# First batch of a cross-attention and feed-forward block on one core: attention by token halves, merged key and value transfers

### What is the reference?

```python
def attn(q, k, v, mask):                     # q: layernorm(x), k = v = ctx_1024
    xq = q.reshape(b, s, 8, 4, 16)
    xk = k.reshape(b, t, 8, 16)
    xv = v.reshape(b, t, 8, 16)
    scores = jnp.einsum('bsgrd,btgd->bgrst', xq, xk) / math.sqrt(16) + mask
    probs = jax.nn.softmax(scores, axis=-1)
    return jnp.einsum('bgrst,btgd->bsgrd', probs, xv).reshape(b, s, 512)

def ffn(x):                                  # weights dequantised by blocks of 128x128
    g = linear_dsv3(xf, w1, w1_scale)
    u = linear_dsv3(xf, w3, w3_scale)
    return linear_dsv3(jax.nn.silu(g) * u, w2, w2_scale)

x = x + attn(layernorm(x), ctx_1024, ctx_1024, mask)
x = x + ffn(layernorm(x))
```

### What does the change do?

In batch 0 the scores, the shift by the maxima, the exponentials and the values are worked out by token halves of 128 instead of pairs of 128-feature groups. The maxima are no longer split into two parts. The division by the sums is one chain of four VectorE operations over 512 columns for each half, where it was four chains over 256. The Newton step of batch 0's inverse roots moves from GpSimd to VectorE, the mask's low part from VectorE to GpSimd, and ScalarE rounds all six early pieces of weights, where it rounded two and a third piece of the next chunk. The keys of a batch come in four transfers instead of eight, the values in one instead of four. The inputs, keys and values of batches 2 and 3 are issued after the weights of later chunks (5, 7, 9 and 11) instead of between those of chunks 2 to 4, and the mask's and selector's transfers move to ScalarE's queue.

```diff
-EARLY = 7
+EARLY = 6
...
+        line = GROUPS * HALVES * P
+        def key_rows(b, r):
+            at = kd.offset + b * P * line + r * (16 * line + 32)
+            return bass.AP(kd.tensor, at, [[64 * line, 2], [line, 16], [P, GROUPS * HALVES], [1, 32]])
+        def value_rows(b):
+            return bass.AP(vd.tensor, vd.offset + b * P * line, [[P, 4], [line, 32], [4 * P, OCTS], [1, 32]])
         block = ctx.enter_context(nc.Block())
...
             def load_keys(b):
-                pairs = kd[b].rearrange("(w r d) x (q t) -> w r d x q t", w=2, r=4, q=4)
                 for r in range(4):
-                    for w in range(2):
-                        row = 32 * r + 16 * w
-                        sp.dma_start(kt[row:row + 16, b, :, :], pairs[w, r, :, :, r, :]).then_inc(in_k[b], 16)
+                    sp.dma_start(kt[32 * r:32 * r + 32, b, :, :], key_rows(b, r)).then_inc(in_k[b], 16)
...
+                sp.dma_start(vp[:, b, :, :], value_rows(b)).then_inc(in_v[b], 16)
...
             load_x(0)
-            sp.dma_start(mask_raw[:, :], mask).then_inc(in_mask, 16)
-            sp.dma_start(sel_raw[:, 0:HALVES, :], sel[:, 0:HALVES, :]).then_inc(in_sel, 16)
             sp.dma_start(scl[:, :, :, :], scales).then_inc(in_scl, 16)
             load_weights(0)
...
@@ -280,17 +285,13 @@
             load_x(1)
             load_keys(1)
             load_values(1)
...
-            for k in range(5, len(LOADS)):
+            for k in range(2, len(LOADS)):
                 load_weights(k)
+                if k in (5, 9):
+                    load_x((k + 3) // 4)
+                if k in (7, 11):
+                    load_keys((k + 1) // 4)
+                    load_values((k + 1) // 4)
...
-                pe.wait_ge(top_done, j + 1)
-                pe.transpose(f_ps[:, 0, j * P:(j + 1) * P], tops[:, j, :, :, :].rearrange("p r k z -> p (r k z)"),
-                             ident[:, :]).then_inc(top_turned, 1)
-            def pair_scores(pair):
-                banks = FOURS[pair]
...
+                pe.wait_ge(top_max, j + 1)
+                pe.transpose(banks[:, 3, 0:P], tops[:, j, :, :, :].rearrange("p r k z -> p (r k z)"), ident[:, :]).then_inc(top_turned, 1)
                 for r in range(4):
-                    pe.matmul(banks[:, r, :].rearrange("p (i s) -> p i s", i=2), select,
-                              mask_split[:, :].unsqueeze(1).broadcast_to([P, 2, S]), start=True, stop=False, skip_group_check=True)
-                for i in range(2):
+                    if r == 3:
+                        pe.wait_ge(rows_done, j + 1)
...
-                                         xn[32 * r:32 * r + 32, 2 * pair + i, :], start=False, stop=False, skip_group_check=True)
+                        last = pe.matmul(banks[:, r, o * TILE:(o + 1) * TILE], keys(0, o, r), xn[32 * r:32 * r + 32, o, at],
+                                         start=False, stop=False, skip_group_check=True)
                 last.then_inc(s_done, 2)
...
+            def half_shift(j):
+                if j == 0:
+                    pe.wait_ge(sel_done, 1)
+                at = slice(j * TILE, (j + 1) * TILE)
+                for o in range(OCTS):
                     for r in range(4):
-                        last = pe.matmul(banks[:, r, i * S:(i + 1) * S], top_sel[:, r, 2 * q:2 * q + 2, :].rearrange("p w t -> p (w t)"),
...
+                        row = slice(32 * r, 32 * r + 32)
+                        last = pe.matmul(FOURS[j][:, r, o * TILE:(o + 1) * TILE],
+                                         top_sel[row, 2 * o:2 * o + 2, :].rearrange("p w t -> p (w t)"), top_rows[row, at],
+                                         start=False, stop=True, skip_group_check=True)
                 last.then_inc(sh_done, 2)
-            def sum_turn_input():
-                for j in range(2):
-                    for o in range(OCTS):
-                        last = pe.matmul(t_bank(0, 1, j)[:, o * P:(o + 1) * P], xs[:, o, tokens(0, j)], ident[:, :],
-                                         start=(o == 0), stop=False, skip_group_check=True)
+            def half_values(j, i):
+                if (j, i) == (0, 0):
+                    pe.wait_ge(in_v[0], 16)
+                pe.wait_ge(e_done, 2 if j == 0 else 3 + i)
...
+                for r in range(4):
+                    last = pe.matmul(sums[32 * r:32 * r + 32, :], ones_p[:, :, :].rearrange("p w d -> p (w d)"), weights[:, r, :],
+                                     start=True, stop=True, skip_group_check=True)
+                last.then_inc(v_done, 1)
+            def sum_turn_input(j):
+                pe.wait_ge(a_done, 2)
+                for o in range(OCTS):
+                    last = pe.matmul(t_bank(0, 1, j)[:, o * P:(o + 1) * P], xs[:, o, tokens(0, j)], ident[:, :],
+                                     start=(o == 0), stop=False, skip_group_check=True)
                 last.then_inc(xs_read, 1)
...
-                    pe.wait_ge(a_done, o + 1)
-                    for j in range(2):
-                        last = pe.matmul(t_bank(0, 1, j)[:, o * P:(o + 1) * P], att[:, o, j * TILE:(j + 1) * TILE], ident[:, :],
-                                         start=False, stop=(o == OCTS - 1), skip_group_check=True)
-                        if o == OCTS - 1:
-                            last.then_inc(x_turned, 1)
...
             def scores(q):
                 b, o = divmod(q, OCTS)
...
             token_masks(0, [s_ps[:, r, :] for r in range(4)])
+            token_masks(1, [f_ps[:, r, :] for r in range(2)])
             back(0, 0, 0)
-            token_masks(1, [f_ps[:, r, :] for r in range(2)])
-            pe.wait_ge(in_k[0], 16 * 8)
+            back(0, 0, 1)
+            pe.wait_ge(in_k[0], 16 * 4)
             token_scores(0)
-            back(0, 0, 1)
             pe.wait_ge(xn_done, 2)
             token_masks(1, [f_ps[:, r, :] for r in range(2, 4)])
             token_scores(1)
...
+            half_scores(0)
+            half_shift(0)
+            half_scores(1)
+            half_shift(1)
+            for j in range(2):
+                for i in range(2):
+                    half_values(j, i)
+            for j in range(2):
+                sum_turn_input(j)
+            for j in range(2):
+                sum_turn_attention(j)
             warm(8)
             back(0, 1, 0)
             back(0, 1, 1)
-            warm(4)
...
+                if b > 0:
+                    dve.bn_aggr(mv[:, k, :], stat6[:, k, :]).then_inc(ln_stat, 1)
+                else:
+                    link(dve.bn_aggr(mv[:, k, :], stat6[:, k, :]))
+                    dve.tensor_scalar(ve[:, k:k + 1], mv[:, k, 1:2], EPS, None, ALU.add).then_inc(ln_stat, 1)
+            def newton_of(k):
+                dve.wait_ge(ln_stat, k + 1)
+                dve.wait_ge(ln_root, k + 1)
+                v, y, t, z = ve[:, k:k + 1], root[:, k:k + 1], newton[:, k, 0:1], newton[:, k, 1:2]
+                link(dve.tensor_scalar(t, y, y, v, ALU.mult, ALU.mult))
+                link(dve.tensor_scalar(z, t, -0.5, 1.5, ALU.mult, ALU.add))
+                dve.tensor_tensor(rstd[:, k:k + 1], y, z, ALU.mult).then_inc(ln_rstd, 1)
...
+            def half_weigh(j):
+                values, sums = half_out(j)
+                blocks = xn[:, 2 * j:2 * j + 2, :].rearrange("p o s -> p (o s)").rearrange("p (a c) -> p a c", c=32)
+                inverse = x_tok[:, j, :]
+                dve.wait_ge(v_done, 2 * j + 2)
+                link(dve.transpose(blocks, sums.rearrange("p (a c) -> p a c", c=32)))
+                link(dve.reciprocal(inv[:, :, :], blocks.rearrange("p a (w d) -> p a w d", w=2)[:, :, :, 0]))
+                link(dve.transpose(inverse.rearrange("p (a w d) -> p a w d", w=2, d=16),
+                                   inv[:, :, :].unsqueeze(3).broadcast_to([P, 2 * TB, 2, 16])))
+                dve.tensor_tensor(att[:, :, j * TILE:(j + 1) * TILE], values.rearrange("p (o t) -> p o t", o=OCTS),
+                                  inverse.rearrange("p (o t) -> p o t", o=OCTS), ALU.mult).then_inc(a_done, 2)
...
-            dve.wait_ge(const_pool, 8)
             dve.wait_ge(in_ident, 16)
-            dve.tensor_reduce(pick_top[:, :, :], sel_raw[:, HALVES, :].rearrange("p (r k z) -> p r z k", k=4, z=8)[:, :, :, 1:3],
-                              AX.X, ALU.add, negate=True).then_inc(pick_done, 1)
+            dve.tensor_reduce(ident[:, :], sel_raw[:, HALVES, :].unsqueeze(2), AX.X, ALU.max, negate=True).then_inc(ident_done, 1)
+            dve.tensor_reduce(pick_top[:, :], sel_raw[:, HALVES, :].rearrange("p (r k z) -> p z r k", r=4, k=4)[:, :, :, 0], AX.X,
+                              ALU.add).then_inc(pick_done, 1)
             dve.tensor_reduce(pick[:, :, :], sel_raw[:, HALVES, :].rearrange("p (w x k c) -> p x w k c", w=2, x=8, k=2)[:, 0:4, :, :, 0],
                               AX.X, ALU.add, negate=True).then_inc(pick_done, 1)
             statistics(0, 0, 0)
             statistics(0, 0, 1)
```

(167 more changed lines are left out.)

51 lines of the change are left out of this document (7 added, 44 removed).

### What did one profiled run look like?

The page is one execution under the profiler, slowest core; times in us unless marked ns, Lnnn a source line. Parts: engine busy times, 40 slices in busy tenths (PEclk is TensorE's granted clock), DMA queues, the critical chain, the costliest instruction groups (busy, mean ns, idle before and its releaser), DMA issues.

```text
span 345.6 us, 7410 instructions
## 1 busy us (share of the span) xinstructions
PE 324.3 (94%) x2767; PEld 294.9 (85%) x2767; DVE 183.2 (53%) x403; ACT 188.7 (55%) x526; POOL 182.2 (53%) x230
## 2 busy tenths in 40 slices
PE   7898688389999989999999999999999999999996
PEld 3666388379989989998999999899899999999995
DVE  2547666166785954557556635566664513333332
ACT  2358276489979822444756432374575413666640
POOL 5242857376877881235644840326536812466650
PEclk9999899969999999999999999999999999999999
DMA  6842135642554340103222230222321401232101
GB/s 180 232 119 83 37 89 156 192 109 80 137 150 109 93 132 22 63 30 84 71 65 61 62 93 0 66 54 65 94 64 30 123 31 63 63 91 93 33 1 61
DMA packets 30547, 29.20 MB, mean 84 GB/s; under 512 B 12720, under 2 KB 19376, under 8 KB 30512
## 3 DMA queue, kind: packets, MB, share of 16 engines
q1 hardware_dynamic: 28336, 28.47, 29.3%
q10 hardware_dynamic: 2176, 0.26, 0.5%
HBM read 26.63 MB, written 2.10 MB: 83 GB/s over the span
## 4 chain that ended last, share of the span: by engine, by line
PE 85%; DVE 3%; SPq 3%; POOL 2%; ACT 2%; issue 2%; DMA 1%; ACTq 1%; POOLq 0%; DVEq 0%
PE f_ps L456 16%; PE f_ps L458 15%; PE f_ps L457 15%; PE f_ps L474 8%; PE f_ps L475 7%; PE f_ps L476 7%; PE s_ps L423 2%; PE s_ps L402 2%; PE s_ps L425 2%; SPq L250 2%; PE s_ps L400 2%; PE s_ps L411 2%; PE s_ps L325 1%; ACTq L772 1%; PE s_ps L316 1%
## 5 line engine op out<-in xcount | busy, mean ns | idle before, releaser
L850 POOL TENSOR_TENSOR w_lo<-w_raw,w_hi 128x512 fp32r<-128x512 f32 x87 | 111.5, 1292 | 51.0 <-DVE w_hi L641 35.7
L456 PE MATMUL f_ps<-xn_hi,w_hi 128*128 128x256 f32 x448 | 129.9, 290 | 1.8 <-issue 1.4
L458 PE MATMUL f_ps<-xn_lo,w_hi 128*128 128x256 f32 x448 | 126.6, 282 | 0.0
L457 PE MATMUL f_ps<-xn_hi,w_lo 128*128 128x256 f32 x448 | 126.4, 282 | 0.0
L731 ACT ACTIVATE w_raw<-w_raw,scl 128x128 f32<-128x128 f32 x348 | 107.7, 390 | 7.7 <-DMA w_raw<-w_dram 7.7
L456 PEld LDWEIGHTS f_ps<-xn_hi,w_hi 128*128 128x128 f32 x448 | 85.4, 191 | 10.4 <-issue 9.8
L457 PEld LDWEIGHTS f_ps<-xn_hi,w_lo 128*128 128x128 f32 x448 | 85.5, 191 | 0.0
L458 PEld LDWEIGHTS f_ps<-xn_lo,w_hi 128*128 128x128 f32 x448 | 85.3, 190 | 0.0
L863 POOL TENSOR_TENSOR h_lo<-h,h_hi 128x256 fp32r<-128x256 f32 x56 | 41.4, 740 | 73.5 <-ACT h_hi L764 59.5
L618 DVE SCALAR_TENSOR_TENSOR tg<-th,f_ps 128x256 f32<-128x256 f32 x56 | 23.5, 420 | 84.3 <-ACT th L755 84.2
L474 PE MATMUL f_ps<-h_hi,w_hi 128*128 128x256 f32 x224 | 64.1, 286 | 0.0
(11 more groups left out here) (115 smaller groups left out, 302.4 us busy)
## 6 DMA issues: line engine op xcount, KB each, us to landing
w_raw<-w_dram SPq DMA_DIRECT2D x87, 256.0 KB, 2.7
xs<-xr_dram SPq DMA_DIRECT2D x8, 256.0 KB, 4.3
out_dram<-xs SPq DMA_DIRECT2D x8, 256.0 KB, 2.3
kt<-kd_dram SPq DMA_DIRECT2D x24, 32.0 KB, 2.7
kt<-kd_dram ACTq DMA_DIRECT2D x8, 32.0 KB, 4.6
vp<-vd_dram SPq DMA_DIRECT2D x16, 16.0 KB, 2.1
e<-mask_dram SPq DMA_DIRECT2D x1, 128.0 KB, 3.8
e<-sel_dram SPq DMA_DIRECT2D x1, 128.0 KB, 3.6
```

The lines of the kernel that those rows point to most:

```text
L456: pe.matmul(dst, w_hi[:, ring, kind, o, :], xn_hi[:, b % 2, o, :], start=(o == 0), stop=False)
L457: pe.matmul(dst, w_lo[:, ring, kind, o, :], xn_hi[:, b % 2, o, :], start=False, stop=False)
L458: last = pe.matmul(dst, w_hi[:, ring, kind, o, :], xn_lo[:, b % 2, o, :], start=False, stop=(o == OCTS - 1))
L850: pool.tensor_tensor(w_lo[:, slot, kind, :, :], w_raw[:, kind, k % RAW, :, :], w_hi[:, slot, kind, :, :].bitcast(F32), ALU.subtract).then_ ...
```

### What were the times without the change?

| | before |
|---|---|
| time, median of three runs | 347.25 us |
| profiled execution, its own time | 347.44 us |
| profiled execution, its span | 345.6 us |
| TensorE busy | 324.3 us (94%) |
| ScalarE busy | 188.7 us (55%) |
| VectorE busy | 183.2 us (53%) |
| GpSimd busy | 182.2 us (53%) |
| chain that ended last, by engine | PE 85% |

### Did it help?

Slower: a run takes 4.8% more time than it did.

The changed kernel takes 364.03 us (median of four runs, 363.19 to 364.87), against 347.41 us for the kernel before in the same set: ratio 1.0484, 95% interval 1.0451 to 1.0518. It is 16.6 us slower. The forecast was 335.8 us.

The account below looks back on a forecast made before the run. TensorE, nearly always busy from step 0, was taken to set the end, so gains lay only in its waits: 347.25 - 7 (hole and slow matmuls) - 4.5 (prologue) = 335.75 us, expected 335.8 us, from 331 to 341.

Parts of the forecast that it names:

- merging makes twelve issues five: SyncE's queue, keys and values of batch 3: fewer issues than the 8.5 us of them, at about 0.65 us a transfer.
- The hole in TensorE's work: TensorE's wait of 5.78 us before the matmuls at 70.04 us, begun in SyncE's queue; expected to go.
- the slow matmuls: TensorE's matmuls after the hole, 0.41 us each at 72.71 us at the lower clock; their going worth about 2 us.
- The later order takes them out of the stretch where the weights have no lead: Key and value issues on SyncE's queue come later; with the merging, expected to remove TensorE's wait of 5.78 us.
- The prologue: The stretch before step 0, ending near 42.25 us; counted 4.5 us shorter from an earlier last division and overlapped roots.
- The last division: In the prologue, ending at 33.57 us; unsplit maxima, earlier exponentials and two chains were to end it 3 to 4 us sooner.
- The overlap of the two inverse roots: Prologue, 33.57 to 39.92 us: Newton step on VectorE lets the second root overlap the first, worth 1 to 2 us.
- The named way to the slow side: ScalarE, rounding all early pieces, delays exponentials and starves first steps; hole reappears behind it; about 349 us, chance of slower 0.03.

### Why was the prediction wrong?

**The main cause: the merged key transfers are slow, because the outermost dimension of their source is 2.** The change joins two transfers of 16 rows into one whose source is walked as 2 times 16 rows. With the key and value transfers alone divided again the changed kernel took 343.9 us instead of 364.0 us, so the merges cost it 20 us. In the changed kernel such a transfer of 64 KB holds the issuing queue for 2.36 us when nothing else moves, and for up to 6.5 us when the other queue's transfers run beside it; an unmerged one of 32 KB held it for 0.63 us. With only the source's walk and the order of its rows in memory changed, and 64 KB, 512 pieces and four dimensions kept, the queue is held for 1.17 us with 4 outermost and for 0.63 us with 16; with 32 outermost, in three dimensions, it is 0.63 us too. The kernels took:

| changed kernel, its key transfers | us | keys hold ScalarE's queue until | first feed-forward matmul |
|---|---|---|---|
| merged, source 2 x 16 rows (the change) | 364.0 | 20.4 us | 54.6 us |
| merged, 4 x 8 rows | 348.3 | 14.6 us | 48.0 us |
| merged, 16 x 2 rows | 338.2 | 4.4 us | 40.1 us |
| merged, 32 rows | 337.1 | 4.4 us | 39.4 us |
| divided as before, 16 rows | 343.9 | 7.0 us | 40.4 us |

(In the lines of 4, 16 and 32 rows the values are also laid out as 128 rows instead of 4 x 32. The times of the queue are the keys' alone; how the total is shared between keys and values was not tried apart.) Put on the kernel before by themselves, the merges cost 22 us (346.84 to 369.23 us).

The reason is that the outermost dimension sets how many transfer engines work. The traces have the completion updates that each transfer's semaphore received: 3 for a key transfer with 2 outermost, 5 with 4 outermost, 16 with 16 and with 32. While such keys were being moved, the rate was 27 GB/s with 2 outermost and 52 GB/s with 4. The Trainium skill, on the page "DMA: Bandwidth & Descriptors", section "Why a DMA increments its semaphore by 16 and not by 1", states that the number of engines is the largest, up to 16, that divides the slowest dimension of both sides, which gives 2, 4 and 16 here. The traces agree: at 2 and 4 the updates are one more than that, and at 16 as many; what sends the one more, no run shows. From 16 to 32 outermost the queue's time stays at 0.63 us. In these runs an issue's time follows the transfer ahead on its queue: a value transfer of 128 rows took 1.14 us to issue behind keys with 4 outermost and 0.63 us behind keys with 16 or 32.

**The step that failed** is "merging makes twelve issues five", with "about 0.65 us a transfer": it took the price of an issue, 0.65 us, as a constant of the instruction and multiplied it by a smaller count. The price was read from transfers with 16 or 32 rows outermost, and the diff showed the new walk, `[[64 * line, 2], [line, 16], ...]`. Five issues cost 10.4 us, not 3.2 us. The second fault is a term that the sum put at nothing: ScalarE issues batch 0's keys itself, in front of the mask's copy, and they hold it until 20.4 us, so that the first feed-forward matmul comes 12.5 us later.

**The hole in TensorE's work was explained rightly.** The prediction said that SyncE's 8.5 us of key and value issues starve ScalarE and then TensorE for 5.78 us, and that with cheap issues the hole and the slow matmuls behind it go, worth 7 us. With the merged transfers stored so that 32 key rows and 128 value rows are outermost (the 32-row layout) the keys and values of a batch hold the queue for 3.5 us, TensorE's waits in the steps are all 1.0 us or less, and the steps take 296.3 us instead of 303.5 us: 7.2 us. In the change as made the same mechanism works the other way: 10.4 us of issues, holes of 3.0 and 5.9 us, steps of 307.2 us.

**"The later order takes them out of the stretch where the weights have no lead" is true in part.** With the transfers divided again and the new order, ScalarE still waited up to 6.7 us for weights and TensorE up to 3.7 us, and the steps took 300.7 us, 2.8 us less than before. With the order and attention of before and the 32-row layout they took 298.0 us, 5.5 us less, with a longest wait of 1.7 us. So most of the 7.2 us needs the short issues.

**The prologue was forecast 4.5 us shorter and became 12.5 us longer; without the slow transfers it is 2.7 us shorter, and most of that is not the rewriting's.** The mask is copied at 21.7 us instead of 8.0 us, 13.7 us later, and all that follows in the prologue gains only 1.2 us of that back. The 32-row layout put on the kernel before, with nothing else of the change, already brings the first feed-forward matmul from 42.09 to 39.83 us; the changed kernel with that layout has it at 39.37 us. With these transfers in both kernels the rewritten prologue is thus worth 0.5 us, and with divided transfers in both 1.7 us (42.09 to 40.39 us), where 4.5 us were forecast. Of the parts, read in the changed kernel with the 32-row layout:

- The last division was forecast 3 to 4 us sooner than 33.57 us. It ends at 30.02 us, 3.55 us sooner, which looks right and is partly luck: on the kernel before with the same layout it ends at 31.32 us, so 2.25 us come from the cheaper issues, which the forecast did not count there, and 1.3 us from the rewriting. With divided transfers in both kernels the rewriting brings 2.0 us (33.57 to 31.62 us).
- One thing that the rewriting spends is seen in the traces. The change puts the transposes of both token halves in front of the first scores, so that these wait for the normalisation of the second half, which ends at 12.13 us. The first scores come at 12.77 us, against 10.81 us with the old order of TensorE's work and the same layout; those of the second half come at 14.54 against 13.92 us.
- The overlap of the two inverse roots was forecast at 1 to 2 us and gave nothing: from the last division to the first feed-forward matmul it is 9.35 us, before 8.52 us. The roots do overlap, but both Newton steps now stand in VectorE's own queue, with a normalisation of 0.81 us between them. The Newton step's last operation on VectorE takes 1.21 us instead of 0.16 us when GpSimd is in a 128x512 subtraction or addition, and such work now stands in front of GpSimd's queue at that point. The timeline of the changed kernel with its transfers divided:

```profile
34.65 0.16 DVE L584 TENSOR_TENSOR rstd<-root,newton 128x1 f32<-128x1 f32 x1
34.82 1.26 POOL L889 TENSOR_TENSOR xs<-xs,att 128x512 f32<-128x512 f32 x1
...
36.04 1.26 POOL L894 TENSOR_TENSOR w_lo<-w_raw,w_hi 128x512 fp32r<-128x512 f32 x1
...
36.11 1.21 DVE L584 TENSOR_TENSOR rstd<-root,newton 128x1 f32<-128x1 f32 x1
37.26 1.26 POOL L889 TENSOR_TENSOR xs<-xs,att 128x512 f32<-128x512 f32 x1
```

  The same operation, on the same shape: the first ends before GpSimd's addition begins, the second begins 0.07 us after the subtraction and ends with it. Without these 1.05 us, by my estimate from the rows, the stretch from the first statistics to the last normalisation would be 5.1 us, before 5.8 us: 0.7 us gained, still under the forecast. In the 32-row kernel TensorE's granted clock is also 0.60 and 0.55 from 36 to 40 us, just ahead of the first feed-forward matmul; the changed kernel with its transfers divided has 1.00 there, and its stretch is 8.77 us.

**The named way to the slow side was another one.** It blamed ScalarE's extra rounding. What delayed ScalarE was its own issues. Its busy time is 190.2 us against 188.7 us before, and with the 32-row layout the same rounding stands in a kernel of 337.1 us: no cost of it can be seen, though no run took it away. The range of 331 to 341 us holds the kernel that the prediction had in mind, not the one that the diff described.

### What carries over to other kernels?

Before merging transfers, look at the outermost dimension of the source in the new walk (that of the destination was not varied by itself): here 64 KB held the queue for 2.36, 1.17 and 0.63 us with 2, 4 and 16 outermost, and it is an arrangement of the arrays on the host, outside the measured time, that puts 16 or more there. Issues cost time on the engine that makes them: whatever stands behind them on that engine, here the mask's copy, waits for the slowest. And a price read in a trace holds for the shape it was read from; a merge changes the shape.

### What did the runs show of the hardware?

- The time of an issue follows the transfer ahead on the same queue, where that one goes over few engines. In the changed kernel the weights behind a merged value transfer (4 outermost) took 1.16 us to issue, and 0.59 us behind the divided values of the kernel before.
- Slow transfers of both queues slow each other: ScalarE's key transfers took 4.3, then 6.5 us each to issue while SyncE was issuing weights and, from 12.5 us, its own keys; SyncE's keys alone took 2.36 us. SyncE's weights behind the first value transfer took 4.5 us to issue beside ScalarE's keys, and 0.62 us with the 32-row layout. With the merges on the kernel before, a key transfer landed 13.5 us after its issue.
- A VectorE operation of 128x1 elements with two inputs took 1.21 us beside a GpSimd operation of 128x512, and 0.16 us without it. Two operations with one tensor input just before it, beside the same GpSimd work, kept their times in the same trace (0.27 and 0.15 us). The Trainium skill, page "SBUF — State Buffer", section "SBUF: two separate sides", says that VectorE and GpSimd share one pair of ports under a lock held for the whole instruction, and that a VectorE operation with two inputs from SBUF needs it against a GpSimd operation that reads from there. The trace agrees, with 1.21 us; no run here moved the operation to test it.
